# Mask rows for all 16 steps made once in the prologue, instead of one GpSimd pass per step

## The chip, the cores and the metric

The kernel runs on one core of a Trainium2 chip. Its engines are TensorE (PE, matrix products), VectorE (DVE), ScalarE (ACT), GpSimd (POOL) and SyncE (SP, which here issues nearly all DMAs, in the order of its queue). The metric is the device time of one execution in microseconds.

## What is computed

Three blocks follow each other on x of shape (4, 128, 128): a Perceiver-like cross-attention of 4 layers over a context of 2048 rows, a causal self-attention, and a mixture of 8 experts. The change lies in the first. Cut to what matters:

```python
# 4 layers, 4 batches; x: (4,128,128), src: (4,2048,128), dist: (4,128,2048), bias: (4,1,1,2048)
for i in range(4):
    q = einsum('bfd,dnh->bfnh', norm(x), Wq[i]) / 8          # 16 heads of 64
    k = einsum('btd,dnh->btnh', src, Wk[i]); v = einsum('btd,dnh->btnh', src, Wv[i])
    hbias = relu(dist[..., None] * Wth[i] + bth[i])          # K = 32 hidden units
    qs_bias = hbias @ Wto[i] + bto[i]                        # one number per (b, f, t)
    logits = einsum('btnh,bfnh->bnft', k, q) + bias + qs_bias
    x = x + einsum('bfnh,nhd->bfd', softmax(logits) @ v, Wo[i])
    x = x + relu(norm(x) @ Wf1[i] + bf1[i]) @ Wf2[i] + bf2[i]
```

The kernel needs, for each of the 16 pairs of layer and batch, a bias tile of 128 x 2048: the sum of 32 scaled rectified copies of `dist`, plus the mask row `bias` of the batch, plus the layer's number `bto`. All of it is held times 64 (`Q_UP`).

## The kernel before

**Steps.** The cross-attention is a loop over 16 steps, one per layer and batch; step s uses batch s % 4. A step has 16 slots, one per head. In slot j TensorE makes the scores of the head in two halves (`scores`, L417) and mixes older heads' probabilities with the context (`mix`, L440). VectorE adds the bias tile and takes the minimum of the negated row in one custom pass per half (`negative_maximum`, L749). ScalarE takes the exponential (L628). GpSimd splits the result into two float16 parts: the upper part by a cast (`upper_of`, L310), the lower part by two subtractions (`lower_of`, L319). SP turns each part with a transposing DMA (L259), and TensorE consumes it some slots later. The probabilities have two buffers, so VectorE's first pass of slot j waits until GpSimd has done the first half of the subtraction of slot j - 2.

**The bias of the next step** is made beside this. In each slot ScalarE makes two of the 32 units (L558) and VectorE adds them to a running sum in PSUM (`add_unit`, L672). TensorE does a quarter of every odd one with diagonal matrices (L453), which GpSimd makes anew at layer changes, in steps 2, 6 and 10 one per slot (L349). The very first addition of a step takes as its start not PSUM but the tile `mask` in SBUF, 128 x 2048, in which each partition holds the mask row, with bto and the factor 64 already in it.

**How `mask` comes about.** After slot 8's first turn SP waits until the step's first addition has read the old tile, and then loads the row of step s + 2's batch, broadcast to 128 partitions (L289, semaphore `mask_loaded`). After slot 10 GpSimd waits for the load and makes (mask + bto) * 64 in place (L377, `mask_ready`). The next step's first addition waits for `mask_ready`.

**The prologue** (`prologue`) makes the first step's bias alone, and everything the loop needs. VectorE adds the 32 units k = 0 to 31 (L1114, L1117) and adds the mask tile after k = 4 (L1124, semaphore `mask_used`). In between VectorE and ScalarE empty PSUM banks for TensorE, which multiplies the weights of the 4 layers pairwise (L1025: 32 "merge" products, layer by layer, then 3 "query" products); these emptyings (`empty`, L1067, L1069) are placed in VectorE's and ScalarE's order by `due(n, k)`, and an engine that comes to one before its product is done stands there. GpSimd splits the context, twice per batch (`split_natural`, `split_turned`), and makes the mask pass twice (`add_bto`, L972).

SP's queue in the prologue is written out by hand and is worked off in order, a wait holds up all that is behind it. Before: the small loads, the first mask load (L926), context(0,0), weights(0), context(0,1), weights(1), context(1,0), context(1,1), parts(0), then a wait for `mask_used` and the second mask load (L935), and behind it context(2,0), the stores of the merged weights of the first round (store(0)), weights(2), context(2,1), parts(1), one `side` load, context(3,0), store(1), weights(3), context(3,1), parts(2), parts(3), store(2). context(i, w) is a load of 1024 KB, weights(i) one of 2048 KB, parts(i) a store of 1024 KB, store(i) two of 1024 KB each. context(i, 0) waits for the split before it and weights(i) for TensorE's use of the buffer. The loop begins when every engine is through with the prologue.

## Time and profile before

| what | value |
|---|---|
| runs | 2113.53, 2117.34, 2123.63 us; median 2117.34 |
| the profiled execution | 2118.36 us, of which the span from first to last instruction is 2116.6 |
| PE busy | 1907.1 us (90%) |
| DVE busy | 1890.1 us (89%) |
| ACT busy | 1753.7 us (83%) |
| POOL busy | 1782.1 us (84%) |
| transposing DMAs probs_t<-part | 512, median 4.5 us to landing |
| mask loads | 16 of 1024 KB, median 6.5 us to landing |
| queue q1 | 84.6% of 16 engines' span, 358.06 MB |

The prologue ends at about 108 us, steps 0 to 14 run to about 1846 us, step 15 to about 1966 us, the other two blocks to the end. Busy shares are averages over these parts. In the rows below PE, DVE, ACT and POOL are the engines, SPq is SP's queue; a number in square brackets is the time that the engine stood idle before the instruction, with what released it.

### The profile page before, as it was taken

To read this page: it belongs to the slowest core of one execution; us is meant where nothing else is said; L and a number is where in the kernel's file an instruction comes from. 1 tells how busy PE (TensorE), PEld (TensorE's weight loads), DVE (VectorE), ACT (ScalarE), POOL (GpSimd) and SP (SyncE) were. 2 spreads that over 40 slices of the span, in tenths; PEclk is the share of its full clock that TensorE was granted. 3 is DMA by queue.
4 is the path that set the end of the run, shared out by engine and by line. 5 is a ranking of instruction groups with operands and counts; after the bars stand their busy time and mean duration, and the time that the engine had idled before them with its cause. 6 is when DMAs were issued, how large, how long until landed. Compare 5 with 4: busy or idle time off the path is not lost. (4 is left out here: it accounts for less than half of the span.)

```text
span 2116.6 us, 33591 instructions
## 1 busy us (share of the span) xinstructions
PE 1907.1 (90%) x11978; PEld 1252.1 (59%) x11978; DVE 1890.1 (89%) x2869; ACT 1753.7 (83%) x1658; POOL 1782.1 (84%) x1039
## 2 busy tenths in 40 slices
PE   3679899998999899999999899989999899988779
PEld 3636566565656565655656565656666565665566
DVE  8989999999999899999999999999999999965431
ACT  5989899998989799988989898989999899843343
POOL 6379889998999899998989899998999899999100
PEclk9989999999999999999999999999999999999689
DMA  8759998989999999989999999999898989898300
GB/s 313 293 116 192 175 175 168 181 163 184 176 199 172 158 184 173 183 174 181 172 196 174 188 172 172 177 189 181 170 205 159 175 170 173 152 176 153 104 1 6
DMA packets 1080030, 361.27 MB, mean 171 GB/s; under 512 B 1066540, under 2 KB 1069112, under 8 KB 1070008
## 3 DMA queue, kind: packets, MB, share of 16 engines
q1 hardware_dynamic: 1079720, 358.06, 84.6%
q8 instruction: 97, 1.59, 0.3%
q10 hardware_dynamic: 144, 1.05, 0.2%
q14 instruction: 69, 0.57, 0.1%
HBM read 79.86 MB, written 10.75 MB: 43 GB/s over the span
## 5 line engine op out<-in xcount | busy, mean ns | idle before, releaser
L558 ACT ACTIVATE unit<-side,gw_all 128x2048 f32<-128x2048 f32 x480 | 1003.4, 2091 | 150.8 <-DVE ps_g L672 146.9
L319 POOL TENSOR_TENSOR part<-probs,part 128x1024 f16<-128x1024 f32 x512 | 1105.5, 2181 | 21.2 <-DMA probs_t<-part 2.0
L672 DVE SCALAR_TENSOR_TENSOR ps_g<-unit,gw_all,ps_g 128x1536 f32<-128x1536 f32 x450 | 937.1, 2082 | 0.2 <-issue 0.2
L440 PE MATMUL ps_u<-probs_t,ctx_h 128*128 128x256 f16 x6144 | 759.0, 274 | 44.2 <-DMA probs_t<-part 43.2
L417 PE MATMUL ps_s<-ctx_t,q_t 128*128 128x512 f16 x2976 | 730.6, 382 | 70.0 <-DVE tops L749 67.4
L440 PEld LDWEIGHTS ps_u<-probs_t,ctx_h 128*128 128x128 f16 x6144 | 598.4, 98 | 236.6 <-issue 77.2
L749 DVE CUSTOM_DVE_ANT_0 probs<-ps_s,bias 128x1024 f32<-128x1024 f32 x496 | 605.7, 1221 | 23.5 <-issue 21.8
L310 POOL CAST part<-probs 128x2048 f16<-128x2048 f32 x256 | 484.2, 1891 | 102.7 <-ACT probs L628 94.9
L417 PEld LDWEIGHTS ps_s<-ctx_t,q_t 128*128 128x128 f16 x2976 | 272.9, 98 | 479.6 <-DVE tops L749 180.7
L628 ACT ACTIVATE probs<-probs,negmax 128x2048 f32<-128x2048 f32 x256 | 510.6, 1995 | 47.8 <-DVE negmax L782 47.8
L453 PE MATMUL ps_g<-unit,diag 128*128 128x512 f32 x450 | 231.7, 597 | 6.7 <-DVE ps_g L672 6.7
L463 PE MATMUL ps_m<-w_value,mix_t 128*128 128x128 f32 x512 | 82.7, 285 | 6.8 <-DVE q_t L763 6.3
L1025 PE MATMUL ps_pro<-raw 64*128 64x128 f32 x256 | 49.9, 429 | 41.9 <-DMA raw<-in_head_weights 22.2
L748 DVE MEMSET pace<- 128x1 f32 x512 | 30.2, 59 | 61.4 <-PE ps_s L417 36.2
L1084 ACT ACTIVATE unit<-side,gw_all 128x2048 f32<-128x2048 f32 x32 | 66.9, 2094 | 15.3 <-DVE ps_bias L1117 14.7
L622 ACT ACTIVATE mix_t<-ps_u 128x256 f32<-128x256 f32 x128 | 47.1, 368 | 36.9 <-PE ps_u L440 36.9
L463 PEld LDWEIGHTS ps_m<-w_value,mix_t 128*128 128x128 f32 x512 | 68.9, 196 | 14.0 <-DVE q_t L763 10.2
L453 PEld LDWEIGHTS ps_g<-unit,diag 128*128 128x128 f32 x450 | 68.1, 191 | 13.8 <-issue 11.4
L1117 DVE SCALAR_TENSOR_TENSOR ps_bias<-unit,gw_all,ps_bias 128x2048 f32<-128x2048 f32 x30 | 70.5, 2352 | 3.7 <-ACT unit L1084 1.4
L1025 PEld LDWEIGHTS ps_pro<-raw 64*128 64x128 f32 x256 | 47.6, 327 | 43.9 <-issue 22.4
L474 PE MATMUL ps_m<-x_t,w_score 128*128 128x128 f32 x488 | 64.8, 276 | 0.0
L782 DVE TENSOR_SCALAR negmax<-tops 128x1 f32<-128x1 f32 x256 | 54.9, 214 | 9.1
(202 smaller groups left out, 1209.0 us busy)
## 6 DMA issues: line engine op xcount, KB each, us to landing
mask<-in_mask_Bx1x1xS_ff SPq DMA_DIRECT2D x16, 1024.0 KB, 6.5
side<-in_fside_BxSxS SPq DMA_DIRECT2D x15, 1024.0 KB, 7.4
ctx_h<-ctx_parts SPq DMA_DIRECT2D x15, 1024.0 KB, 6.2
ctx_in_rows<-in_ctx_both SPq DMA_DIRECT2D x8, 1024.0 KB, 11.5
raw<-in_head_weights SPq DMA_DIRECT2D x4, 2048.0 KB, 16.4
probs_t<-part SPq DMA_TRANSPOSE x512, 4.5
ctx_parts<-ctx_h SPq DMA_DIRECT2D x4, 1024.0 KB, 13.5
w<-in_ffn_w SPq DMA_DIRECT2D x2, 2048.0 KB
```

The costliest lines, as they stand in the source:

```text
L310: pool.tensor_copy(part[:, j % 2, 0, :], probs[:, j % 2, :]).then_inc(upper_part, 1)
L319: pool.tensor_tensor(part[:, j % 2, 1, lo:hi], probs[:, j % 2, lo:hi], part[:, j % 2, 0, lo:hi], ALU.subtract).then_inc(done, 1)
L417: mm = pe.matmul(dst[:, c * 512:(c + 1) * 512], q_t[:, q_part, j, :], ctx_t[:, c_part, bcol + lo:bcol + lo + 512], start=(q_part, c_part) ...
L440: mm = pe.matmul(out, ctx_h[:, of % 2, c_part, k, :], probs_t[:, pair % 2, p_part, k, :, :].rearrange("p h f -> p (h f)"), start=k == 0 an ...
L453: pe.matmul(ps_g[:, REST:T], diag[:, j, :], unit[:, m % 2, REST:T], start=False, stop=True, skip_group_check=True).then_inc(quarter_added, 1)
L463: mm = pe.matmul(ps_m[:, i * 128:(i + 1) * 128], mix_t[:, i * 128:(i + 1) * 128], w_value[:, head + i, :], start=True, stop=True)
L558: act.activation(unit[:, m % 2, :], side[:, lo:lo + T], ACT.Relu, scale=gw(to, k), bias=gw(to, K + k)).then_inc(unit_ready, 1)
L628: act.activation(probs[:, j % 2, :], probs[:, j % 2, :], ACT.Exp, scale=-1.0, bias=negmax[:, j % 2:j % 2 + 1], accum_out=sums[:, j:j + 1]) ...
L672: dve.scalar_tensor_tensor(out=bias[:, 1 - par, :] if m == K - 1 else ps_g[:, 0:hi], in0=unit[:, m % 2, 0:hi], scalar=gw(s + 1, 2 * K + m) ...
L749: dve.tensor_tensor_reduce(probs[:, j % 2, lo:lo + T // 2], src[:, 0:T // 2], bias[:, par, lo:lo + T // 2], -1.0 / Q_UP, HIGH, ALU.add, AL ...
L1025: mm = pe.matmul(bank[:, k * 128:(k + 1) * 128], raw[rows_, i % 2, 2 * w, pair, :], raw[rows_, i % 2, 2 * w + 1, pair, :], start=True, sto ...
L1117: dve.scalar_tensor_tensor(out=bias[:, 0, :] if k == K - 1 else ps_bias[:, 0:hi], in0=unit[:, k % 2, 0:hi], scalar=gw_all[:, 2 * K + k:2 * ...
```

## The change

GpSimd's pass of each step (L377) and the prologue's two (L972) go. In their place the host lays out the mask as 16 rows, one per step (`mask_by_step`, 16 x 2048), and bto as 16 numbers (`bto_by_step`); the prologue loads both, GpSimd makes (row + bto) * 64 once on 16 partitions, and SP stores the 16 finished rows to a DRAM tensor `mask_rows_ready`. All later mask loads read one finished row of it, broadcast to 128 partitions, and their users wait for `mask_loaded` alone. In SP's prologue queue the first mask load moves behind weights(1), the store of the rows stands before context(0,1), each with its wait. The prologue's addition of the mask tile moves from after k = 4 to after k = 12. The second mask load and its wait for `mask_used` keep their place in SP's queue.

```diff
--- before.py
+++ after.py
@@ -91,7 +91,7 @@
     x_dram = a["x_rows"]
     ctx_dram = a["ctx_both"]
     side_dram = a["fside_BxSxS2_0"]
-    mask_dram = a["mask_Bx1x1xS2_ff0"].rearrange("b o n t -> (b o n) t")
+    mask_dram = nc.dram_tensor("mask_rows_ready", (STEPS, T), F32, kind="Internal").ap()
 
     with ExitStack() as top:
         def sem(name):
@@ -285,8 +285,7 @@
                 if j == 8 and s + 2 < STEPS:
 
                     sp.wait_ge(bias_added, at(s, UNITS, 1))
-                    b2 = (s + 2) % B
-                    sp.dma_start(mask[:, :], mask_dram[b2:b2 + 1, :].to_broadcast([128, T])).then_inc(mask_loaded, 16)
+                    sp.dma_start(mask[:, :], mask_dram[s + 2:s + 3, :].to_broadcast([128, T])).then_inc(mask_loaded, 16)
                 if j == 3 and kind != FIRST and s % B == 0:
 
                     sp.wait_ge(small, small_count(kind, s, 3))
@@ -372,9 +371,6 @@
                 if j == 4 and kind != FIRST:
                     root(1, s)
                 lower_of(kind, s, j)
-                if j == 10 and s + 2 < STEPS:
-                    pool.wait_ge(mask_loaded, at(s, 16, 48))
-                    pool.tensor_scalar(mask[:, :], mask[:, :], gw(s + 2, 3 * K), Q_UP, ALU.add, ALU.mult).then_inc(mask_ready, 1)
             if kind == LAST:
                 add_pair(s, 5)
                 early_root(3, slice(2, 3), 0)
@@ -666,7 +662,7 @@
             if kind == FIRST and m == 0:
                 dve.wait_ge(opened, 1)
             if m == 0:
-                dve.wait_ge(mask_ready, at(s, 1, 2))
+                dve.wait_ge(mask_loaded, at(s, 16, 32))
             if m and m - 1 in BY_TENSOR:
                 dve.wait_ge(quarter_added, at(s, QUARTERS, BY_TENSOR.index(m - 1) + 1))
             dve.scalar_tensor_tensor(out=bias[:, 1 - par, :] if m == K - 1 else ps_g[:, 0:hi], in0=unit[:, m % 2, 0:hi],
@@ -849,6 +845,8 @@
         raw = sbuf(tmp, "raw", [128, 2, 4, PAIRS, 128])
         ctx_in_rows = sbuf(tmp, "ctx_in_rows", [128, 2, T])
         w_other = sbuf(tmp, "w_other", [128, 2, NH, 128])
+        mask_rows = sbuf(tmp, "mask_rows", [STEPS, T])
+        bto_rows = sbuf(tmp, "bto_rows", [STEPS, 1])
         ps = psum(tmp, "ps_pro", [128, RING, 512])
         ps_bias = psum(tmp, "ps_bias", [128, T])
 
@@ -864,6 +862,7 @@
         consts = v["consts"]
         rows, powed, gw_own = sem("rows"), sem("powed"), sem("gw_own")
         mask_used = sem("mask_used")
+        mask_rows_in, mask_rows_done, mask_rows_out = sem("mask_rows_in"), sem("mask_rows_done"), sem("mask_rows_out")
         upper_ctx, lower_ctx = sem("upper_ctx"), sem("lower_ctx")
         upper_turned_ctx, lower_turned_ctx = sem("upper_turned_ctx"), sem("lower_turned_ctx")
         uppers = sem("uppers")
@@ -923,11 +922,16 @@
             sp.dma_start(gw_all[:, :], a["side_weights"].to_broadcast([128, L * 4 * K])).then_inc(gw_in, 16)
             sp.dma_start(x_all[:, :, :], v["x_dram"]).then_inc(x_in, 16)
             sp.dma_start(bf1_t[:, :], a["bf1_columns"]).then_inc(bf1_in, 16)
-            sp.dma_start(mask[:, :], v["mask_dram"][0:1, :].to_broadcast([128, T])).then_inc(mask_loaded, 16)
+            sp.dma_start(mask_rows[:, :], a["mask_by_step"]).then_inc(mask_rows_in, 16)
+            sp.dma_start(bto_rows[:, :], a["bto_by_step"]).then_inc(mask_rows_in, 16)
             context(0, 0)
             weights(0)
+            sp.wait_ge(mask_rows_done, 1)
+            sp.dma_start(v["mask_dram"], mask_rows[:, :]).then_inc(mask_rows_out, 16)
             context(0, 1)
             weights(1)
+            sp.wait_ge(mask_rows_out, 16)
+            sp.dma_start(mask[:, :], v["mask_dram"][0:1, :].to_broadcast([128, T])).then_inc(mask_loaded, 16)
             context(1, 0)
             context(1, 1)
             parts(0)
@@ -966,12 +970,6 @@
                                pattern=[[-1, 128]], channel_multiplier=1).then_inc(consts, 1)
             pool.wait_ge(gw_in, 16)
 
-            def add_bto(n):
-
-                pool.wait_ge(mask_loaded, 16 * (n + 1))
-                pool.tensor_scalar(mask[:, :], mask[:, :], gw_all[:, 3 * K:3 * K + 1], Q_UP,
-                                   ALU.add, ALU.mult).then_inc(mask_ready, 1)
-
             def split_natural(i):
 
                 par = 1 - i % 2
@@ -994,14 +992,15 @@
 
             pool.wait_ge(rows, 1)
             pool.tensor_tensor(rdev[:, :], dev[:, :], half[:, 1:2].to_broadcast([128, B]), ALU.pow).then_inc(powed, 1)
-            add_bto(0)
+            pool.wait_ge(mask_rows_in, 32)
+            pool.tensor_scalar(mask_rows[:, :], mask_rows[:, :], bto_rows[:, 0:1], Q_UP,
+                               ALU.add, ALU.mult).then_inc(mask_rows_done, 1)
             split_natural(0)
             pool.wait_ge(rows, 2)
             pool.tensor_tensor(dev[:, 0:1], moments[:, 0, 1:2], half[:, 0:1], ALU.pow).then_inc(powed, 1)
             split_turned(0)
             split_natural(1)
             split_turned(1)
-            add_bto(1)
             split_natural(2)
             split_turned(2)
             split_natural(3)
@@ -1117,9 +1116,9 @@
                     dve.scalar_tensor_tensor(out=bias[:, 0, :] if k == K - 1 else ps_bias[:, 0:hi], in0=unit[:, k % 2, 0:hi],
                                              scalar=gw_all[:, 2 * K + k:2 * K + k + 1], in1=ps_bias[:, 0:hi],
                                              op0=ALU.mult, op1=ALU.add).then_inc(first_added, 1)
-                if k == 4:
-
-                    dve.wait_ge(mask_ready, 1)
+                if k == 12:
+
+                    dve.wait_ge(mask_loaded, 16)
                     dve.wait_ge(first_added, k + 1)
                     dve.tensor_tensor(ps_bias[:, :], ps_bias[:, :], mask[:, :], ALU.add).then_inc(mask_used, 1)
                     dve.wait_ge(mask_used, 1)
@@ -1583,7 +1582,7 @@
             ins.then_inc(y_out, 1)
 
 
-_INS = ["fside_BxSxS2_0", "mask_Bx1x1xS2_ff0"] + \
+_INS = ["fside_BxSxS2_0"] + \
     ["L0_xattn_" + n for n in ("Wf1", "Wf2", "bf2")] + \
     ["L0_ffn_b2"]
 
@@ -1624,6 +1623,8 @@
     side_weights[0, :, 1, :] = np.asarray(given["L0_xattn_bth"])
     side_weights[0, :, 2, :] = np.asarray(given["L0_xattn_Wto"]).reshape(L, K)
     side_weights[0, :, 3, 0:1] = np.asarray(given["L0_xattn_bto"])
+    arrays["mask_by_step"] = np.ascontiguousarray(np.tile(np.asarray(given["mask_Bx1x1xS2_ff0"]).reshape(B, T), (L, 1)))
+    arrays["bto_by_step"] = np.ascontiguousarray(np.repeat(np.asarray(given["L0_xattn_bto"]).reshape(L), B).reshape(STEPS, 1))
     arrays["side_weights"] = side_weights.reshape(1, L * 4 * K)
     arrays["bf1_columns"] = np.ascontiguousarray(np.asarray(given["L0_xattn_bf1"]).reshape(L * FC, 128).T)
     arrays["x_rows"] = np.ascontiguousarray(np.asarray(given["x"]).transpose(1, 0, 2))
```

## Rows read from the trace of the kernel before

**Rows 1.** Stretches, one a step, 0 to 14: sum and mean busy us.
```profile
sum 1738.00, PE 1627.65 PEld 1032.23 DVE 1677.07 ACT 1572.05 POOL 1608.28; mean PE 108.51 PEld 68.82 DVE 111.80 ACT 104.80 POOL 107.22
```

**Rows 2.** Waits, 108 to 1846 us: engine, line <- releaser: us, times, longest.
```profile
DVE pace L748 <- PE ps_s L417: 32.6, 50, 6.3
DVE probs L749 <- issue: 13.5, 11, 5.0
...
POOL part L310 <- ACT probs L628: 92.8, 74, 5.0
```

**Rows 3.** Timeline, step 2: start us, us, engine line op, [idle before].
```profile
430.45 1.99 POOL L377 TENSOR_SCALAR mask<-mask,gw_all 128x2048 f32<-128x2048 f32 x1
...
430.39 2.35 DVE L672 SCALAR_TENSOR_TENSOR ps_g<-unit,gw_all,ps_g 128x2048 f32<-128x2048 f32 x1
```

**Rows 4.** Timeline of POOL, DVE and ACT, steps 2 and 3.
```profile
434.72 4.24 POOL L319 TENSOR_TENSOR part<-probs,part 128x1024 f16<-128x1024 f32 x2
...
462.22 1.89 POOL L310 CAST part<-probs 128x2048 f16<-128x2048 f32 x1
464.19 4.24 POOL L319 TENSOR_TENSOR part<-probs,part 128x1024 f16<-128x1024 f32 x2
...
436.90 1.22 DVE L749 CUSTOM_DVE_ANT_0 probs<-ps_s,bias 128x1024 f32<-128x1024 f32 x1 [1.03 <-issue]
...
466.37 1.22 DVE L749 CUSTOM_DVE_ANT_0 probs<-ps_s,bias 128x1024 f32<-128x1024 f32 x1 [1.22 <-issue]
...
474.26 1.22 DVE L749 CUSTOM_DVE_ANT_0 probs<-ps_s,bias 128x1024 f32<-128x1024 f32 x1 [0.61 <-issue]
...
456.50 1.99 ACT L628 ACTIVATE probs<-probs,negmax 128x2048 f32<-128x2048 f32 x1
```

**Rows 5.** Timeline of DVE and POOL at the first addition of a step.
```profile
459.61 2.42 DVE L672 SCALAR_TENSOR_TENSOR ps_g<-unit,gw_all,mask 128x2048 f32<-128x2048 f32 x1
...
691.39 3.13 DVE L672 SCALAR_TENSOR_TENSOR ps_g<-unit,gw_all,mask 128x2048 f32<-128x2048 f32 x1
...
692.46 6.17 POOL L319 TENSOR_TENSOR part<-probs,part 128x1024 f16<-128x1024 f32 x2
```

**Rows 6.** Timeline of POOL in the prologue.
```profile
11.63 1.97 POOL L972 TENSOR_SCALAR mask<-mask,gw_all 128x2048 f32<-128x2048 f32 x1
...
21.93 1.89 POOL L990 CAST ctx_t<-ctx_in_rows 128x2048 f16<-128x2048 f32 x1
...
84.62 4.07 POOL L992 TENSOR_TENSOR ctx_t<-ctx_in_rows,ctx_t 128x2048 f16<-128x2048 f32 x1
```

**Rows 7.** Timeline of SP's queue, the second mask load.
```profile
30.96 0.33 SPq L935 DMA_DIRECT2D mask<-in_mask_Bx1x1xS_ff  x1
```

**Rows 8.** Timeline of DVE in the prologue.
```profile
28.63 2.30 DVE L1124 TENSOR_TENSOR ps_bias<-ps_bias,mask 128x2048 f32<-128x2048 f32 x1
...
36.47 4.16 DVE L1139 TENSOR_SCALAR x_n<-x_all,moments,rdev 128x128 f32<-128x128 f32 x1
...
84.55 0.68 DVE L1067 TENSOR_SCALAR w_score<-ps_pro 128x512 f32<-128x512 f32 x1
...
105.47 2.34 DVE L1117 SCALAR_TENSOR_TENSOR bias<-unit,gw_all,ps_bias 128x2048 f32<-128x2048 f32 x1
```

**Rows 9.** The DMA view, 48 to 81 us of the prologue.
```profile
DMA packets 1427, 12.56 MB, mean 381 GB/s; under 512 B 150, under 2 KB 150, under 8 KB 150
```

**Rows 10.** Timeline of PE: the products of the last weights.
```profile
80.26 11.93 PE L1025 MATMUL ps_pro<-raw 64*128 64x128 f32 x64 [4.01 <-DMA raw<-in_head_weights]
```

**Rows 11.** Timeline of DVE at slot 4 of step 5.
```profile
728.84 0.06 DVE L748 MEMSET pace<- 128x1 f32 x1 [6.35 <-PE ps_s L417]
```

**Rows 12.** Timeline of PE at the start of the loop.
```profile
108.13 2.05 PE L542 MATMUL ps_g<-w_value,ident 128*128 128x512 f32 x2 [10.83 <-PEq L848]
109.97 2.77 PE L417 MATMUL ps_s<-ctx_t,q_t 128*128 128x512 f16 x6
...
118.14 1.47 PE L417 MATMUL ps_s<-ctx_t,q_t 128*128 128x512 f16 x6 [0.15 <-DVE tops L749]
```

More of the change, by code:

```diff
@@ L151, in cross_attention @@
     x_n = sbuf(mem, "x_n", [128, 128])
-    mask_loaded, mask_ready = sem("mask_loaded"), sem("mask_ready")
+    mask_loaded = sem("mask_loaded")
     consts, parts_out = sem("consts"), sem("parts_out")
@@ L843, in prologue @@
     x_t, x_n, bf1_t = v["x_t"], v["x_n"], v["bf1_t"]
-    mask_loaded, mask_ready = v["mask_loaded"], v["mask_ready"]
+    mask_loaded = v["mask_loaded"]
     score_dram, value_dram, parts_dram = v["score_dram"], v["value_dram"], v["parts_dram"]
```

## The prediction

> **What bounds the kernel now.** I read the table of stretches first, one stretch a step. Over steps 0 to 14 (1738 us) VectorE is busy 1677.07 us, 96.5%; ScalarE 1572.05, GpSimd 1608.28, TensorE 1627.65 [rows 1]. So VectorE sets the pace, and the most that any edit off VectorE can give there is its idle 61 us. The waits say what the idle time is: 32.6 us for scores of TensorE, in 50 pieces, and 13.5 us in front of the maximum pass L749 with no releaser named [rows 2]. GpSimd itself waits 92.8 us for ScalarE's exponentials, 74 times: it mostly has slack and catches up [rows 2]. The pass that the change removes is on an engine that is usually not the one waited for.
>
> **The pass in the loop.** Removed: 14 instructions L377 of 1.98 us (28 us of GpSimd), one a step, after slot 10. While it runs, VectorE's add beside it takes 2.35 us, as the last full-width add of the prologue does (2.34, with GpSimd idle) [rows 3, 8], so no contention is bought back [rows 3]. What counts is whether somebody waits for a GpSimd that is 2 us late. In step 2 yes. That step also has the 15 small diag products on GpSimd, so it carries a backlog. The pass ends at 432.4, the two halves of slot 11's subtraction start at 434.72 and the first ends 2.12 us later at 436.84; VectorE's L749 of the slot that reuses this buffer starts at 436.90 after 1.03 us idle. The same stands at 466.37 (1.22 us, half done at 466.31) and 474.26 (0.61 us). The backlog is unbroken between: slot 15's exponential ended at 458.49, GpSimd took it up at 462.2, 3.7 us later, so 2 us removed at 430 are still there at 466 [rows 4]. Steps 6 and 10 are built the same. Over the loop the 13.5 us without a named releaser are 11 pieces: 4.97 at the start, two small ones of 0.57 and 0.17, and 7.8 in eight pieces of this kind, from 0.61 to 1.22 each, in steps 2/3, 6/7 and 10/11. All are shorter than 1.98 us, so they go: -7.8 us.
>
> Something comes back. VectorE's first add of a step, the one that reads the mask from SBUF, takes 3.13 us where it runs beside GpSimd's subtraction, which is stretched to 6.17 us from 4.24 [rows 5]. In steps 3, 7 and 11 it takes only 2.42 or less, since at that moment GpSimd is at a diag product [rows 5]; with GpSimd 2 us early the subtraction will: +0.7 three times, +2 us. Loop: -7.8 + 2 = **-6 us**. Bounds: -28 us (the whole pass, if every step followed GpSimd) and +2 us.
>
> The loop's mask load stays where it was in SP's queue (after slot 8, same wait, 1024 KB); its source is another DRAM tensor of the same row length, cost 0. The add at the start of a step now waits for the load and not the pass; the load lands some 25 us earlier than that add, so it hides. If that cover were gone the cost would be a landing of about 6 us a step.
>
> **The prologue.** Three things happen to SP's one queue.
> (a) A wait for the finished rows stands before context(0,1) and weights(1). GpSimd's new pass takes the place of L972: 1.97 us for 2048 elements a partition, bounded by that for 128 partitions and by nothing for 16; I take 1.97, since the length per partition is unchanged [rows 6]. So it ends at 13.6 as before, and the two loads are issued at about 14 instead of 4. Between them and the start a 1024 KB mask load has left the queue, so they land near 20 and 25; GpSimd wants the first at 21.93 [rows 6], TensorE the second at about 34. Cost 0; if the cover is gone, 2 to 4 us on GpSimd, whose prologue ends at 88.7 [rows 6], 19 us before VectorE's.
> (b) The store of the 16 rows (128 KB) and the wait for it come before the mask load: landing near 18, load near 27, wanted only at k = 12 now. 0, and context(1,0) is up to 2 us late.
> (c) The one that costs. The second mask load waits for mask_used in SP's queue, and that wait is not moved in the code, but the add it waits for is: from after k = 4 to after k = 12. Before, the load was issued at 30.96 [rows 7]. New time T of mask_used: k = 4 ends at 28.5. From there 8 adds at 2.42 (19.4), 3 emptyings at some 0.63 (1.9), the small x_n steps (0.4) and the mask add (2.3) give 52.5, plus the x_n product itself. It took 4.16 us because it stood behind GpSimd's subtraction, and would take 0.35 alone [rows 8]. So T lies between 52.9 and 56.7; I take 54, since it now comes at a time when such a subtraction is already partly over. The Trainium skill (SBUF — State Buffer, "SBUF: two separate sides") says that the port pair shared by VectorE and GpSimd is held by whoever starts first for its whole instruction; the 4.16 us agree, and by it T would be 53 or 56.7 and little between.
>
> Behind the waiting SP stand context(2,0), the stores of merge 0, weights(2), context(2,1), parts(1), side 1, context(3,0), the stores of merge 1 and weights(3). All of it goes out only from T now: with the mask 14 x 1.049 MB = 14.7 MB until weights(3) has landed. The queue delivered 381 GB/s when full [rows 9]: 38.5 us, plus 1.5 for the first bytes: T + 40 = 94. (context(3,0) waits on GpSimd's split of context(2,0), at about T + 14, before the queue runs dry.) By the Trainium skill (DMA: Bandwidth & Descriptors, "Anatomy of one DMA") a transfer takes about 2.0 us plus its bytes at 436 GB/s, which would make it T + 36 and the whole sum 4 us less; the row decides.
>
> Who waits: TensorE starts the merge of the last weights at 80.26, 4.01 us late, released by this very load [rows 10]: it has no slack even now. VectorE's last add ends at 107.8 [rows 8], 27.5 us after that start: 6.4 us for two merges, their emptying and the next unit pass, then 8 adds (2.35) and 4 emptyings (0.68) without a gap, so it moves whole. 94 - 80.3 = **+14 us**. Before that VectorE will have stood for weights(2): they land at about T + 18 = 72 (6 x 1.049 MB), the first merge is emptied at 73.5, and VectorE is there five adds after T, at 67. That stall of 7 us is part of the 14, not on top. Bounds: 0 (the load is hidden after all) and +22 (T = 57, and half clock below). GpSimd's last splits and the stores of merge 2 end near 105, inside the new prologue end of 122.
>
> **Sum.** The profiled execution took 2118.36 us (span 2116.6), 1.0 over the median 2117.34. 2118.4 + 14 - 6 = 2126.4; I predict **2126**, +0.4%. About 0.5% (10.6 us) is what a measurement of this kernel tells from no change.
>
> **Rivals.**
> (1) Faster: the loop follows GpSimd after all. Price: all 14 passes come back, -28, against +14: 2104, -0.6%. For it: stalls such as the 6.35 us wait for scores at 728.84, slot 4 of every second step, seven of them with 20.7 us in all (6.35 is the longest) [rows 11], in which TensorE waited for a transposed tile; if transposes went out 2 us sooner, the backlog of transfers would be shorter there. Against: GpSimd meets a late ScalarE between the pass and slot 4 in most steps, so the 2 us are lost before. It decides if steps other than 2/3, 6/7, 10/11 get shorter by 1.5 us or more. Chance 0.08.
> (2) Not slower: the prologue swallows the late queue (T earlier, transfers denser, or the merges catch up), leaving the -6: 2112, -0.3%. For it: VectorE gains what x_n loses to the port, and two idle stretches of DMA. Against: TensorE waits for weights(3) already. Chance 0.2.
> (3) Slower than forecast: TensorE idles some 9 us before weights(3) and more before weights(2). After the 10.8 us gap at the end of the old prologue six matmuls took 2.77 us, at half the granted clock (1.2 GHz), later 1.47 at the full one (2.4 GHz) [rows 12]. Two to four merges at half clock, at 1.5 us more each, put +3 to +6 on the path: with T = 55, 14 + 1 + 5 - 6: 2132. Chance 0.27.
> The forecast has the remaining 0.45, with its own range 2120 to 2130. If the removed pass left the stalls of steps 2, 6 and 10 standing, the forecast only rises to 2132; that the finished rows are not used is excluded by the diff.
>
> **Range and chances.** 2110 to 2136: it holds the forecast, (3) with both costs at their upper end less one or two us, and most of (2); outside are (1) and the far end. Faster than 2107: 0.08. Slower than 2128: all of (3) but a little, 0.24, and a third of the forecast, 0.16, so 0.4. Within: 0.52.
>
> **What would show it.** Prologue: SP's second mask load at about 54; L909's last issue near 68 and TensorE's wait for it ending near 94; first matmul of the loop at 122 instead of 108. (c) is wrong if that stands under 114. Loop: no idle before L749 without a releaser at the starts of steps 3, 7, 11; step times elsewhere unchanged within 1 us (stalls at slot 4 may wander by some us either way); VectorE's mask add near 3.1 us in those steps as well. From the loop's first matmul to the end it should be 6 us shorter than before; 20 shorter would be rival (1).

## The result, and the profile after

The changed kernel takes 2125.12 us (median of 15 runs, 2120.79 to 2131.07), the kernel before 2116.27 us (15 runs on the same chip, 2110.08 to 2123.63). The ratio is 1.0038 with a 95% interval of 1.0026 to 1.0049: some 9 us slower, within the 0.5% that the prediction called no change, though the interval keeps clear of 1. The forecast was 2126.

The profiled execution of after took 2125.55 us (span 2123.8). Busy time and number of instructions of each engine:

```profile
PE 1909.0 (90%) x11978; PEld 1254.0 (59%) x11978; DVE 1892.5 (89%) x2869; ACT 1753.2 (83%) x1658; POOL 1754.4 (83%) x1024
```

GpSimd has 27.7 us less work than before (1782.1), the other engines the same within 3 us. The kernel is slower all the same, so the answer is not in the busy times but in what stands still. Start with SP's queue and with what it holds up, in the prologue of after (start, duration, engine, line, operation, output<-input):

```profile
12.40 1.96 POOL L996 TENSOR_SCALAR mask_rows<-mask_rows,bto_rows 16x2048 f32<-16x2048 f32 x1
14.39 0.33 SPq L930 DMA_DIRECT2D mask_rows_ready<-mask_rows  x1
17.32 0.33 SPq L934 DMA_DIRECT2D mask<-mask_rows_ready  x1
...
22.37 1.89 POOL L988 CAST ctx_t<-ctx_in_rows 128x2048 f16<-128x2048 f32 x1
31.67 1.89 POOL L980 CAST ctx_h<-ctx_in_rows 128x2048 f16<-128x2048 f32 x1 [3.26 <-DMA ctx_in_rows<-in_ctx_both]
...
34.57 3.23 DVE L1138 TENSOR_SCALAR x_n<-x_all,moments,rdev 128x128 f32<-128x128 f32 x1
...
53.26 2.30 DVE L1123 TENSOR_TENSOR ps_bias<-ps_bias,mask 128x2048 f32<-128x2048 f32 x1
55.58 0.33 SPq L939 DMA_DIRECT2D mask<-mask_rows_ready  x1
57.60 0.45 SPq L908 DMA_DIRECT2D raw<-in_head_weights  x1
72.17 0.43 SPq L908 DMA_DIRECT2D raw<-in_head_weights  x1
74.76 9.59 PE L1024 MATMUL ps_pro<-raw 64*128 64x128 f32 x53 [18.61 <-DMA raw<-in_head_weights]
76.84 0.69 DVE L1066 TENSOR_SCALAR w_other<-ps_pro 128x512 f32<-128x512 f32 x1 [8.24 <-PE ps_pro L1024]
95.02 1.19 PE L1024 MATMUL ps_pro<-raw 64*128 64x128 f32 x4 [8.33 <-DMA raw<-in_head_weights]
...
120.24 2.34 DVE L1116 SCALAR_TENSOR_TENSOR bias<-unit,gw_all,ps_bias 128x2048 f32<-128x2048 f32 x1
122.90 2.04 PE L538 MATMUL ps_g<-w_value,ident 128*128 128x512 f32 x2 [11.21 <-PEq L844]
```

The moved addition of the mask tile ends at 53.26 + 2.30 = 55.56, and 0.02 us later SP, which had waited for it, sends the second mask load. That load went out at 30.96 before [rows 7]. The two weight loads queued behind it arrive so late that TensorE stands 18.61 and 8.33 us; where it waited 4.01 us until 80.26 for the last weights [rows 10], it now waits until 95.02. The last addition of the prologue ends at 122.58 instead of 107.81 [rows 8]. That is **+14.8 us**. The full queue delivered a little more than the 381 GB/s of [rows 9] (packets, bytes and rate from 56 to 95 us of after):

```profile
DMA packets 1799, 15.26 MB, mean 391 GB/s; under 512 B 192, under 2 KB 192, under 8 KB 192
```

From the loop's first matmul to the end of the span it was 2116.6 - 108.13 = 2008.5 us [rows 12], now 2123.8 - 122.90 = 2000.9: 7.6 less in these two executions. By the medians it is 8.9 - 14.8 = **-6 us**. The waits of VectorE over the loop of after, from 120 to 1858 us, and one of GpSimd (engine, line waited at, releaser: us in all, times, longest):

```profile
POOL part L309 <- ACT probs L624: 111.5, 99, 3.3
...
DVE pace L744 <- PE ps_s L413: 19.9, 40, 3.4
...
DVE pace L744 <- POOL part L318: 7.4, 2, 3.7
...
DVE probs L745 <- issue: 5.4, 3, 5.0
```

L745 is the maximum pass (L749 before). Its waits without a named releaser were 13.5 us in 11 pieces [rows 2] and are 5.4 in 3: the 5.0 at the loop's start remains, the eight of steps 2/3, 6/7 and 10/11 are gone. The wait for scores of TensorE fell from 32.6 us [rows 2] to 19.9, while two waits for GpSimd's subtraction make 7.4 us: these two kinds stand at the stalls of slot 4, which come and go from kernel to kernel. GpSimd's wait for ScalarE has grown from 92.8 us [rows 2] to 111.5: most of what GpSimd was given went into waiting longer. But something came back. VectorE and GpSimd of after at the start of step 3:

```profile
472.26 3.77 DVE L668 SCALAR_TENSOR_TENSOR ps_g<-unit,gw_all,mask 128x2048 f32<-128x2048 f32 x1
475.96 1.21 DVE L745 CUSTOM_DVE_ANT_0 probs<-ps_s,bias 128x1024 f32<-128x1024 f32 x1
```
```profile
471.65 0.40 POOL L348 TENSOR_TENSOR diag<-ident,gw_all 128x128 f32<-128x128 f32 x1
471.99 1.89 POOL L309 CAST part<-probs 128x2048 f16<-128x2048 f32 x1
473.96 6.16 POOL L318 TENSOR_TENSOR part<-probs,part 128x1024 f16<-128x1024 f32 x2
```

The maximum passes that had waited 1.03, 1.22 and 0.61 us at this place [rows 4] wait no more: none is left there in the profile of after. But the addition that reads the mask from SBUF takes 3.77 us in place of 2.42 [rows 5]. GpSimd, now 2 us earlier, no longer stands at the small diag product: it has begun its cast 0.27 us before the addition. It is the cast that holds the addition, not the subtraction behind it, as a step in which the addition comes 0.90 us after the cast shows (VectorE, then GpSimd, step 5 of after):

```profile
704.91 3.14 DVE L668 SCALAR_TENSOR_TENSOR ps_g<-unit,gw_all,mask 128x2048 f32<-128x2048 f32 x1
```
```profile
704.01 1.89 POOL L309 CAST part<-probs 128x2048 f16<-128x2048 f32 x1 [0.65 <-ACT probs L624]
```

Delay and duration make 4.04 us in both: the later the addition comes, the less it is lengthened, and it ends 2.15 us after the cast. So it goes in 14 of the 15 additions of after, for delays of 0.10 to 0.91 us. The subtraction that follows then waits in its turn for the addition's end and takes 6.16 us. Over the 15 additions the sum went from 44.1 to 49.0 us.

### The profile page after: what moved, and what is told of

Read it like the earlier page. It is cut to its first block and busy times, and to the rows that moved or that the text cites. A ratio compares the mean times of both kernels' runs of the same rounds, so it can differ in the third digit from the quotient of the medians.

```text
span 2123.8 us, 33579 instructions
## 1 busy us (share of the span) xinstructions
PE 1909.0 (90%) x11978; PEld 1254.0 (59%) x11978; DVE 1892.5 (89%) x2869; ACT 1753.2 (83%) x1658; POOL 1754.4 (83%) x1024
## 5 line engine op out<-in xcount | busy, mean ns | idle before, releaser
L745 DVE CUSTOM_DVE_ANT_0 probs<-ps_s,bias 128x1024 f32<-128x1024 f32 x496 | 605.6, 1221 | 16.9 <-issue 15.7
L624 ACT ACTIVATE probs<-probs,negmax 128x2048 f32<-128x2048 f32 x256 | 510.8, 1995 | 44.5 <-DVE negmax L778 44.4
L1024 PEld LDWEIGHTS ps_pro<-raw 64*128 64x128 f32 x256 | 46.9, 327 | 59.4 <-issue 44.5
## 6 DMA issues: line engine op xcount, KB each, us to landing
ctx_parts<-ctx_h SPq DMA_DIRECT2D x4, 1024.0 KB, 14.9
```

Of the source, the lines that this page charges most:

```text
L624: act.activation(probs[:, j % 2, :], probs[:, j % 2, :], ACT.Exp, scale=-1.0, bias=negmax[:, j % 2:j % 2 + 1], accum_out=sums[:, j:j + 1]) ...
L745: dve.tensor_tensor_reduce(probs[:, j % 2, lo:lo + T // 2], src[:, 0:T // 2], bias[:, par, lo:lo + T // 2], -1.0 / Q_UP, HIGH, ALU.add, AL ...
L1024: mm = pe.matmul(bank[:, k * 128:(k + 1) * 128], raw[rows_, i % 2, 2 * w, pair, :], raw[rows_, i % 2, 2 * w + 1, pair, :], start=True, sto ...
```

## The experiments

Ratios are to the kernel before, from runs of both on one chip, five rounds each. A number behind ± is a standard error; the ratios have 95% intervals. "Loop start" is the start of the loop's first matmul in the profiled execution (108.13 before, 122.90 after), "unnamed waits" the sum at the maximum pass and the pace instruction over steps 0 to 14 (14.0 us before, 6.0 after), "mask additions" the sum of the 15 first additions (44.1 before, 49.0 after).

**1. The queue.** The wait and the second mask load go out behind the last weights.

```diff
             parts(0)
-            sp.wait_ge(mask_used, 1)
-            sp.dma_start(mask[:, :], v["mask_dram"][1:2, :].to_broadcast([128, T])).then_inc(mask_loaded, 16)
             context(2, 0)
...
             weights(3)
+            sp.wait_ge(mask_used, 1)
+            sp.dma_start(mask[:, :], v["mask_dram"][1:2, :].to_broadcast([128, T])).then_inc(mask_loaded, 16)
             context(3, 1)
```

> The changed kernel with one edit: SP's wait for mask_used and the second mask load stand behind weights(3) instead of ahead of context(2,0); the addition stays after k = 12. Theory (the 14.8 us of prologue come from SP's queue standing at that wait): weights(3) lands near 80 us, the loop begins at 107 to 110 us, and the time is the changed kernel's 2125 less 14 = 2111, which is 0.995 to 0.998 of the kernel before. Rival (the moved addition itself, or the loads ordered behind the finished rows, cost the time): the loop still begins near 118 to 123 us and the time stays near 2125.

Measured: 2109.91 us, ratio 0.9969 (0.9953 to 0.9985). SP's queue, TensorE and the loop start of this kernel:

```profile
60.36 0.43 SPq L908 DMA_DIRECT2D raw<-in_head_weights  x1
60.83 0.43 SPq L948 DMA_DIRECT2D mask<-mask_rows_ready  x1
...
76.33 6.48 PE L1024 MATMUL ps_pro<-raw 64*128 64x128 f32 x32 [1.72 <-DMA raw<-in_head_weights]
...
104.97 2.05 PE L538 MATMUL ps_g<-w_value,ident 128*128 128x512 f32 x2 [9.52 <-PEq L844]
```

The last weights are asked for at 60.36 and not at 72.17, and TensorE waits 1.72 us for them and not 8.33. The prologue ends 17.9 us sooner than in after, and the kernel is 16.9 us faster in the means (± 1.3); 15.7 if each is taken against its own runs of the kernel before. So the place of one wait in one queue is worth all of the loss and more. It also shows that the new prologue as such is faster than the old by some 3 us (104.97 against 108.13).

**2. The move of the addition alone.** The kernel before, with nothing changed but the place of the addition.

```diff
-                if k == 4:
+                if k == 12:
```

> The kernel before with one edit: the prologue's addition of the mask tile stands after k = 12 instead of k = 4; passes and loads as they were. Theory (the cost lies wholly in SP's wait for mask_used): mask_used comes near 55 us, weights(3) lands near 95, the loop begins at 121 to 124 us instead of 108, and the time is 14 to 16 us over the kernel before, 2130 to 2132 (ratio 1.007). Rival (the rows' store and the loads ordered behind it take a good part): 5 to 10 us over.

Measured: 2128.13 us (6 runs), ratio 1.0056 (1.0035 to 1.0078), loop start 120.40. Its rows:

```profile
34.03 0.35 DVE L1139 TENSOR_SCALAR x_n<-x_all,moments,rdev 128x128 f32<-128x128 f32 x1
...
52.16 0.33 SPq L935 DMA_DIRECT2D mask<-in_mask_Bx1x1xS_ff  x1
...
92.52 3.75 PE L1025 MATMUL ps_pro<-raw 64*128 64x128 f32 x19 [8.77 <-DMA raw<-in_head_weights]
...
120.40 2.04 PE L542 MATMUL ps_g<-w_value,ident 128*128 128x512 f32 x2 [11.18 <-PEq L848]
```

One changed number costs 12.3 us in the profile and 0.56% in time: the loss is made by the late addition together with the unmoved wait, and nothing of the rows made once is needed for it. By the mean times the kernel is 10.9 us slower, less than the 14 to 16 expected; its loop, which is the old one, would then be 1.4 us shorter than before, which six runs (± 2.3) don't tell from nothing. In passing, the x_n product took 0.35 us here, so T was 52.1, just under the prediction's lower end; in after it took 3.23, in the kernel of experiment 1 2.03, in before 4.16 [rows 8].

**3. The addition early again, in the changed kernel.**

```diff
-                if k == 12:
+                if k == 4:
```

> The changed kernel with one edit: the prologue's addition stands after k = 4 again; all else, SP's order too, as changed. Theory: the first mask load lands at 26 to 28 us, about when k = 4 ends (29 us), mask_used comes near 32, the loop begins at 105 to 109 us, and the time is that of e1 within 2 us, 2106 to 2110. If GpSimd's finished rows were too late for an addition at k = 4, VectorE would stand several us before it and the loop begin at 111 or later.

Measured: 2106.62 us, ratio 0.9962 (0.9945 to 0.9978), loop start 106.37.

```profile
29.26 2.30 DVE L1123 TENSOR_TENSOR ps_bias<-ps_bias,mask 128x2048 f32<-128x2048 f32 x1
31.59 0.33 SPq L939 DMA_DIRECT2D mask<-mask_rows_ready  x1
```

The finished row is there at k = 4 already, the addition ends at 31.56, and the queue is never held long. Undoing the move is as good as moving the wait. It follows that the move to k = 12 protected VectorE from nothing.

**4. Both repairs at once** (the edits of 1 and 3 together).

> The changed kernel with both repairs: the prologue's addition after k = 4 as in e6, and SP's wait and second mask load behind weights(3) as in e1. If either alone already takes the whole queue cost away, it is at e1 and e6, 2105 to 2109; if context(2,0) going out some us earlier than in both still shortens the prologue, its loop begins at 103 to 105 us and it is the fastest.

Measured: 2108.10 us, ratio 0.9975 (0.9958 to 0.9992), loop start 104.94, where experiment 1 alone had 104.97. No better than either alone: once the wait is out of the way of the weights, its place no longer sets the prologue's end.

**5. The removed pass, put back by itself.** From here on the base is the kernel of experiment 1. A pass of the old length (1.9 us; it adds 0 and multiplies by 1) goes back after slot 10, with its wait and its signal, in all 14 steps, in steps 2, 6, 10 alone, or in the other eleven.

```diff
                 lower_of(kind, s, j)
+                if j == 10 and s + 2 < STEPS and (s % 4 == 2):
+                    pool.wait_ge(mask_loaded, at(s, 16, 48))
+                    pool.tensor_scalar(mask[:, :], mask[:, :], 0.0, 1.0, ALU.add, ALU.mult).then_inc(mask_ready, 1)
...
                 dve.wait_ge(mask_loaded, at(s, 16, 32))
+                if s and ((s - 1) % 4 == 2):
+                    dve.wait_ge(mask_ready, sum(1 for t in range(s) if t % 4 == 2))
```

The diff is that of steps 2, 6, 10; for all steps the condition is `s % 4 >= 0`, for the others `s % 4 != 2`.

> e1 with a pass of the old size put back into every one of the 14 steps, at the old place (it adds 0 and multiplies by 1 on the mask tile, and VectorE waits for it). Theory: the loop's gain comes back in full, 7 to 12 us over e1 (2118 to 2123), about the kernel before. If the gain of the loop is chance of how transfers fall, not the pass, e2 is within 3 us of e1.

> e1 with the pass only in steps 2, 6 and 10, those with a diagonal product per slot on GpSimd. Theory (only there does VectorE wait for GpSimd): nearly all of e2's excess over e1 comes with these three, +5 to +9 us over e1, and the idle pieces of 0.6 to 1.2 us before VectorE's maximum pass with no named releaser are back in steps 2/3, 6/7, 10/11. Rival (every step follows GpSimd): a fifth of e2's excess, 1 to 2 us.

> e1 with the pass in the 11 other steps and not in 2, 6, 10. Theory: within 2 us of e1; GpSimd has met a late ScalarE again before anyone waits for it. Rival (every step follows GpSimd, through the transposing transfers and the scores of slot 4): four fifths of e2's excess, +5 us or more, with longer waits for scores at slot 4 of odd steps.

| passes in | median us | ratio (95%) | unnamed waits | mask additions |
|---|---|---|---|---|
| none (experiment 1) | 2109.91 | 0.9969 (0.9953 to 0.9985) | 5.8 | 48.5 |
| all 14 steps | 2109.42 | 0.9974 (0.9961 to 0.9987) | 13.0 | 44.5 |
| steps 2, 6, 10 | 2112.16 | 0.9979 (0.9962 to 0.9996) | 12.5 | 45.1 |
| the other 11 | 2105.85 | 0.9957 (0.9942 to 0.9971) | 5.2 | 48.0 |

By the times this round decides nothing. All passes raise the mean by 2.1 ± 1.4 us and three by 2.3 ± 1.8, where I had expected 7 to 12 and 5 to 9, and 2.1 is inside the 3 us that I had named as the sign of chance. The profiles answer clearly. Three passes bring the waits of 0.3 to 1.2 us in steps 2, 3, 6, 7, 10 and 11 back (the sum goes from 5.8 to 12.5), eleven don't (5.2); and three passes take the mask additions down from 48.5 to 45.1. VectorE and GpSimd in step 2/3 of the kernel with all passes:

```profile
453.55 2.42 DVE L673 SCALAR_TENSOR_TENSOR ps_g<-unit,gw_all,mask 128x2048 f32<-128x2048 f32 x1
...
460.31 1.22 DVE L750 CUSTOM_DVE_ANT_0 probs<-ps_s,bias 128x1024 f32<-128x1024 f32 x1 [1.22 <-issue]
```
```profile
424.47 1.92 POOL L376 TENSOR_SCALAR mask<-mask 128x2048 f32<-128x2048 f32 x1
...
440.06 0.39 POOL L348 TENSOR_TENSOR diag<-ident,gw_all 128x128 f32<-128x128 f32 x1
...
453.78 2.45 POOL L348 TENSOR_TENSOR diag<-ident,gw_all 128x128 f32<-128x128 f32 x1
456.17 1.89 POOL L309 CAST part<-probs 128x2048 f16<-128x2048 f32 x1
458.14 4.23 POOL L318 TENSOR_TENSOR part<-probs,part 128x1024 f16<-128x1024 f32 x2
```

GpSimd starts the cast at 456.17 and the two halves of the subtraction at 458.14; the first is done 2.1 us later, at 460.3, and at 460.31 VectorE goes on. The row at 453.78 tells more: a diag product of 0.39 us took 2.45 beside VectorE's 2.42. So with the pass GpSimd too loses 2 us to the mask addition, in the small product; without it the loss falls in the subtraction, and VectorE, held by the cast, loses 1.4 us as well.

**6. The old loop whole, and the source of the rows.** Two more kernels on the base of experiment 1: the loop of before complete (plain mask rows from the input, pass with bto and 64), and the loop of after reading the plain rows from the input, which leaves bto and the factor 64 out of the biases of steps 2 to 15.

```diff
-                    sp.dma_start(mask[:, :], mask_dram[s + 2:s + 3, :].to_broadcast([128, T])).then_inc(mask_loaded, 16)
+                    sp.dma_start(mask[:, :], a["mask_by_step"][s + 2:s + 3, :].to_broadcast([128, T])).then_inc(mask_loaded, 16)
...
+                if j == 10 and s + 2 < STEPS:
+                    pool.wait_ge(mask_loaded, at(s, 16, 48))
+                    pool.tensor_scalar(mask[:, :], mask[:, :], gw(s + 2, 3 * K), Q_UP, ALU.add, ALU.mult).then_inc(mask_ready, 1)
```

The second kernel has the first change alone. The first also has VectorE's wait for the pass.

> The changed prologue (with SP's wait moved, as in e1) and the loop of before: plain rows from the input, GpSimd's pass with bto in all 14 steps. Theory: the kernel before less what the prologue gains (3 us): 2112 to 2113, so 4 us over e1. If instead the whole of e1's gain comes from the prologue, e8 is within 1 us of e1.

> e1, but the 14 mask loads of the loop read the plain rows from the input tensor, not the finished rows from the internal DRAM tensor; bto and the factor 64 are left out for these steps. If the tensor that is read makes a difference to the loop (e2, with its passes, came out about 5 us under the kernel before, of which the prologue explains 2 to 3), e7 is 2 to 4 us slower than e1. If it makes none, within 2 us of e1.

Measured: old loop 2112.14 us, 0.9986 (0.9970 to 1.0002), unnamed waits 15.0, mask additions 44.4; plain rows without the pass 2108.63 us, 0.9969 (0.9952 to 0.9986). The source of the load makes no difference (0.9969 in both). With experiment 5 there are now three kernels with the pass in steps 2, 6, 10 and five without it (experiments 1, 3 and 4, the eleven passes, the plain rows). Their means are 2110.75 and 2107.68 us: the three passes cost **3.1 ± 0.9 us**, or 2.8 if each kernel is taken against its own runs of the kernel before. The eleven others cost nothing that shows (+0.4, and -1.7 ± 1.3, by two comparisons).

**7. What the mask tile itself costs.** The prediction priced a collision of the first addition with GpSimd; this measures all of it. The first addition becomes a product that doesn't read `mask`, and so the mask and bto are left out of steps 1 to 15. In a second kernel the 14 mask loads of the loop go as well.

```diff
+            if m == 0:
+                dve.tensor_scalar(ps_g[:, :], unit[:, 0, :], gw(s + 1, 2 * K), None, ALU.mult).then_inc(bias_added, 1)
+                return
```

> e1, but the first addition of each step multiplies the unit into PSUM without reading the mask tile (mask and bto are left out of steps 1 to 15; the loads stay). It prices the meeting of a VectorE instruction with two SBUF inputs and GpSimd. If the 13 us that e1's 15 first additions take over 2.35 us each are all on the path, e9 is 11 to 14 us under e1; if ScalarE and TensorE hold the step anyway, 3 us or less. GpSimd's subtraction beside it should take 4.2 us, not 6.2.

> e9 and without the 14 mask loads of the loop (14 x 1024 KB of 358 MB; the same parts of the result are left out). If the waits for scores at slot 4 come from transposes queued behind bulk loads of the same queue in general, a load less at slot 8 does not touch slot 4 and e10 is within 3 us of e9. If the loop is bound by the sum of all transfers, it is 10 us or more under e9.

Measured: 2086.09 us (5 runs), 0.9868 (0.9844 to 0.9891) without the tile, 2079.49 us (4 runs), 0.9845 (0.9821 to 0.9869) without the loads too. The same instructions of VectorE (first addition) and GpSimd (subtraction) between 120 and 1836 us, in after and in the kernel without the tile (count | busy us, mean ns | idle before):

```profile
L668 DVE SCALAR_TENSOR_TENSOR ps_g<-unit,gw_all,mask 128x2048 f32<-128x2048 f32 x15 | 49.0, 3269 | 0.0
...
L318 POOL TENSOR_TENSOR part<-probs,part 128x1024 f16<-128x1024 f32 x473 | 1028.7, 2196 | 18.5 <-DMA probs_t<-part 0.7
```
```profile
L669 DVE TENSOR_SCALAR ps_g<-unit,gw_all 128x2048 f32<-128x2048 f32 x14 | 32.9, 2349 | 0.0
...
L318 POOL TENSOR_TENSOR part<-probs,part 128x1024 f16<-128x1024 f32 x484 | 1024.9, 2139 | 18.6 <-DMA probs_t<-part 0.4
```

(The window leaves out one of the second kernel's 15.) One addition of 3269 ns becomes one of 2349: 14 us over the 15. On GpSimd 57 ns in the mean over 473 pieces are 27 us, which is what 14 pairs of subtractions of 6.16 us in place of 4.24 make. The mean time fell by 23 us against experiment 1 (22 by the ratios), where I had expected 14 at most, VectorE's share alone. That GpSimd's lengthened subtractions are partly on the path too is the likely reason; no run here takes them away and leaves the addition long. The loads are worth another 5 ± 2 us.

**8. The row by way of TensorE.** If the tile is the cost, the row can reach PSUM without it. The prologue splits the finished rows into three bfloat16 parts; each step loads 3 x 2048 of them (12 KB in place of 1024), TensorE writes their sum into `ps_g` with a matrix of ones before the step's first addition, and this then reads PSUM like all others.

```diff
+        def seed(t):
...
+            pe.wait_ge(mask3_loaded, 16 * (t + 1))
+            for c in range(4):
+                mm = pe.matmul(ps_g[:, c * 512:(c + 1) * 512], ones3[:, :], mask3[:, c * 512:(c + 1) * 512],
+                               start=True, stop=True)
+            mm.then_inc(seeded, 1)
...
-                                     scalar=gw(s + 1, 2 * K + m), in1=mask[:, :] if m == 0 else ps_g[:, 0:hi],
+                                     scalar=gw(s + 1, 2 * K + m), in1=ps_g[:, 0:hi],
```

> The whole result, with what e9 and e10 priced taken out of VectorE's way: GpSimd splits the finished rows in the prologue into three bfloat16 parts (on 128 partitions of 256 elements), each step loads its row as 3 x 2048 (12 KB in place of 1024 KB), and TensorE writes it into ps_g by four matmuls with a 3 x 128 tile of ones after the last use of ps_g in slot 15; VectorE's first addition then reads PSUM like all others. SP's wait is gone from the head of the queue as in e1. If the four matmuls (0.2 to 0.3 us each) fit between mix and the first scores, it comes near e10: 2079 to 2085, ratio 0.984 to 0.987. If VectorE's first addition then waits for them at each step, up to 1 us a step more: 2085 to 2095.

Measured: **2082.29 us** (5 runs, 2081.50 to 2090.01), ratio 0.9863 (0.9836 to 0.9889) to the kernel before, and below the whole range of after's runs. The start of step 3 in this kernel:

```profile
451.10 1.03 PE L531 MATMUL ps_g<-mask,ones 3*128 3x512 bf16 x4
452.26 2.35 DVE L681 SCALAR_TENSOR_TENSOR ps_g<-unit,gw_all,ps_g 128x2048 f32<-128x2048 f32 x1
454.54 1.22 DVE L758 CUSTOM_DVE_ANT_0 probs<-ps_s,bias 128x1024 f32<-128x1024 f32 x1
```

Four matmuls, 1.03 us, stand for a load of 1 MB, and the addition takes 2.35 or 2.36 us in every step.

## Why the prediction was right, step by step

**(a) and (b), cost 0: held.** The pass over 16 partitions took 1.96 us (1.97 for 128 partitions [rows 6]) and ended at 14.36. GpSimd found the turned context at 22.37 without waiting. It waited 3.26 us for context(1,0) at 31.67, more than the 2 us allowed for, but far from VectorE's path: in experiment 1 this wait's queue is the same up to there, and the prologue is shorter than before.

**(c), +14: held, +14.8.** T = 55.56 for 54. All of the difference is the x_n product, which took 3.23 us where about 1.5 was allowed; the rest of the sum for T was right to 0.2 us. The prediction read the rule of the shared port as "53 or 56.7 and little between". The traces have values between: the product starts while a subtraction of 4.08 us is under way and ends 0.08 us after it, so it takes what is left of the subtraction. Weights(3) in use at 95.02, which is T + 39.5, for T + 40. TensorE's wait for weights(2) ended at 74.76 (72), VectorE's stall there was 8.24 us (7). From the last weights to the prologue's end it took 122.58 - 95.02 = 27.6 us, as before (27.5): the chain moved whole. Experiments 1 and 2 show the cause from both sides, by taking the wait out of the queue's way and by making it late in the kernel before. By the figure that the prediction took from the Trainium skill (DMA: Bandwidth & Descriptors, "Anatomy of one DMA") it would have been T + 36. That section gives the figure for DMAs issued by GpSimd, and these are issued by SP; the trace does not agree with it, a full queue here kept to 391 GB/s. A part that the sum did not see: the new prologue is some 1 to 3 us shorter than the old when nothing holds the queue (loop start 104.9 to 106.9 in the kernels of experiments 1 and 3 to 8). The +14.8 is thus 17.9 for the queue, less 3.

**The loop, -7.8: held as a count of waits.** All eight waits are gone (14.0 to 6.0 us unnamed), and experiment 5 shows that the passes of steps 2, 6 and 10, and they alone, make them.

**The collision, +2: right in place, wrong in the cause, too small.** It came in steps 3, 7 and 11 as forecast, but at 3.77 to 3.95 us for 2.4, not 3.13: +4.9 in the sum. The prediction blamed the subtraction, and took the 3.13 of one meeting [rows 5] as the price of all. What holds the addition is the cast ahead of the subtraction, for as long as the cast has left: 0.10 to 0.27 us after its start in these steps, 0.9 in most others. It also priced only VectorE's side, where experiment 7 points to GpSimd's as well.

**The sum of the loop, -6: the size is right, the reason is half of it.** Between before and after the loop is 6 us shorter (7.6 in the two profiles). Put back alone, the three passes cost 3.1 ± 0.9, about what -7.8 + 4.9 gives. The other 3 us belong to neither term, and to that extent the hit on -6 is luck: in the three kernels that have these passes behind the new prologue, the time from the prologue's end to the run's end is still some 3 us shorter than in the kernel before (2004.8 against 2007.5, mean time less the one profiled prologue of each). No experiment here tells why; the stalls for scores at slot 4, 20.7 us in seven pieces before [rows 11] and 14.9 in after, wander from kernel to kernel by as much. That stays open.

**The total.** The forecast started from a profiled execution of 2118.4 us, 2 over the median of the 15 runs (2116.27), and added 8; measured are 8.9 on 2116.27. Part of the agreement at 2126 against 2125.12 comes from that start.

**Rivals.** (1), the loop following GpSimd with -28, fell: with all 14 passes put back the ratio is 0.9974 against 0.9969, and GpSimd spends the gift waiting for ScalarE, 111.5 us for 92.8. Its sign did show, so the sign was badly chosen: from first addition to first addition, steps 1, 5 and 13 of after are 3.2, 3.3 and 1.8 us shorter than before. But with all passes put back steps 1 and 5 are as short (115.5 and 118.6 us, in after 115.9 and 118.3, in before 119.1 and 121.6), so the removed pass is not what shortened them. (2), a prologue that swallows the late queue, fell by 14.8 us. (3), merges at half clock after TensorE's gaps, did not occur. Stretches of after (start:end and length, busy us of PE, PEld, DVE, ACT, POOL, then granted clock of TensorE as a share of 2.4 GHz, DMA share, GB/s):

```profile
56.20:74.70 18.50, 0.00 (x0) 0.00 (x0) 11.67 (x6) 9.39 (x7) 5.96 (x2) 1.00 0.99 368
86.70:95.00 8.30, 0.00 (x0) 0.01 (x1) 7.87 (x5) 5.31 (x5) 4.45 (x2) 1.00 1.01 416
95.00:107.00 12.00, 11.98 (x65) 11.77 (x65) 6.16 (x5) 8.19 (x8) 5.97 (x2) 1.00 0.93 389
111.70:122.80 11.10, 0.00 (x0) 0.00 (x0) 10.88 (x7) 7.44 (x7) 0.00 (x0) 0.61 0.00 0
```

TensorE stands for 18.5 and 8.3 us and the granted clock stays at 1.00, also while it merges afterwards; in the gap ahead of the loop it falls to 0.61, as the half-speed scores before did [rows 12].

## What to carry to other kernels

A wait in a queue that works in order costs what stands behind it, so when you move a piece of work later, look for every queue that waits for it: here a load sent out 25 us later made the prologue 15 us longer, and moving the wait behind the last weights gave 16 or 17 back. Removing work from an engine that mostly waits is worth only the places where somebody waits for it, and there look at which instruction it will meet next once it is early, and at what moment. A tile that exists only to be added once can be cheaper to write into PSUM by a few small matmuls than to hold and read: that took 1.1% more off (ratio 0.9969 to 0.9863), where the change with its queue put right had gained 0.3%.

## What the runs showed of the hardware

- An addition of VectorE with both tensors in SBUF and a GpSimd instruction that reads SBUF do not run together: whichever starts second waits for the first. Behind a cast the addition ends 2.14 to 2.17 us after the cast's end, in 139 meetings in eleven kernels, whether it came 0.07 or 1.25 us after the cast's start (3.97 down to 2.79 us); the cast keeps its 1.89. The subtractions that come next, during the addition, take 6.16 us instead of 4.24. Where the addition starts first it takes 2.35 to 2.43 us, and a diag product started during it 2.45 instead of 0.39. The same addition reading PSUM takes 2.35 in every step. The Trainium skill (SBUF — State Buffer, "SBUF: two separate sides") has the shared port held by one instruction to its end; all of these agree. To take the tile out of 15 steps was worth 23 us here, on a kernel where both engines are busy over 80%.
- The product x_n of 128 x 128 took 0.35, 2.03, 3.23 and 4.16 us in four kernels. In the three slow ones it started 0.01 us before to 2.13 us after a subtraction of GpSimd of 4.07 or 4.08 us, and ended 0.08 us after it: an instruction of a third of a microsecond can carry 4 us.
- The granted clock did not fall in two gaps of TensorE of 18.5 and 8.3 us in the prologue, and did in one of 11.1 us at its end. What tells the gaps apart, no run shows.
